# N-gram embedding gathers unrolled in a straight line, with indices read from the id table, and the id computation reordered before them

## The edit

The loop over blocks becomes a straight line of 96 gathers, which take their offsets from `ids` itself, so that `id_ring`, its copy and the wait on that copy are gone. The order within a block becomes table by table, and block 0 waits for each table's ids by itself. The hash step puts an offset of -(25000-1)/2 ahead of the rounding, so that the rounded quotient is the floor and the two correction operations go. The turned ids of each table land in a PSUM bank of their own. The clears of `gramsT`, `xs`, `veo`, `row`, `seen` and `picks`, which stood ahead of the hash on VectorE, are placed between and behind its three steps.

```diff
--- before.py
+++ after.py
@@ -162,9 +162,8 @@
         tok_f = sb("tok_f", [NT, HALO + P + 2], F32)
         hsh = sb("hsh", [NT, NG, P + 1], F32)
         h_t = sb("h_t", [NT, P + 1], F32)
-        h_q = sb("h_q", [NT, NG, P + 1], F32)
+        h_q = sb("h_q", [NT, P + 1], F32)
         ids = sb("ids", [P, NT, NG], U32)
-        id_ring = sb("id_ring", [P, 2, TPB * NG], U32)
 
 
         grams_mem = sb("grams_mem", [P, 2 * TPB * NG * C], F32)
@@ -360,24 +359,21 @@
                       allow_small_or_imprecise_dtypes=True).then_inc(sem("iotas"), 1)
 
 
-            pool.wait_ge(sem("ids_made"), 1)
-
             def gather(b, u):
 
-                hold(pool, sem(f"grams_in{u}"), 16 * TPB * NG * ((b - u) // 2) if isinstance(b, int)
-                      else 8 * TPB * NG * (b - u))
-                pool.tensor_copy(id_ring[:, u, :].rearrange("p (t n) -> p t n", n=NG),
-                                 ids[:, bass.ds(b * TPB, TPB), :]).then_inc(sem("ids_staged"), 1)
-                hold(pool, sem("ids_staged"), b + 1)
-                hold(pool, sem("grams_used"), b - 1)
-                for t in range(TPB):
-                    for n in range(NG):
-                        k = t * NG + n
+                if b >= 2:
+                    hold(pool, sem(f"grams_in{u}"), 16 * TPB * NG * (b // 2))
+                    hold(pool, sem("grams_used"), b - 1)
+                for n in range(NG):
+                    if b == 0:
+                        hold(pool, sem("ids_made"), n + 1)
+                    for t in range(TPB):
                         pool.indirect_dma_start(grams[:, u, t, n, :], None, emb[n],
-                                                bass.IndirectOffsetOnAxis(ap=id_ring[:, u, k:k + 1], axis=0))\
+                                                bass.IndirectOffsetOnAxis(ap=ids[:, b * TPB + t, n:n + 1], axis=0))\
                             .then_inc(sem(f"grams_in{u}"), 16)
 
-            steps(pool, 0, 2, 7, 2, B - 1, gather)
+            for b in range(B):
+                gather(b, b % 2)
 
 
             pool.wait_ge(sem("pads_in"), 16)
@@ -445,10 +441,9 @@
         def _(pe):
 
             pe.wait_ge(sem("ident_made"), 1)
-            pe.wait_ge(sem("hashed"), 1)
             for n in range(NG):
-                last = pe.transpose(bank[0][:, n * NT:(n + 1) * NT], hsh[:, n, 1:], ident[0:NT, 0:NT])
-            last.then_inc(sem("ids_turned"), 1)
+                pe.wait_ge(sem("hashed"), n + 1)
+                pe.transpose(bank[5 + n][:, 0:NT], hsh[:, n, 1:], ident[0:NT, 0:NT]).then_inc(sem("ids_turned"), 1)
             pe.wait_ge(sem("wemb_in"), 16)
             for n in range(NG):
                 last = pe.transpose(bank[1][:, n * C:(n + 1) * C], wemb[:, n * C:(n + 1) * C], ident[:, :])
@@ -864,12 +859,6 @@
             dve.memset(onesf[:, :], 1.0)
             dve.memset(eps[:, :], EPS)
             dve.memset(four[:, :], CAP)
-            dve.memset(gramsT[:, :, :, :], 0.0)
-            dve.memset(xs[:, :, :, :], 1.0)
-            dve.memset(veo[:, :, :, :, :], 0.0)
-            dve.memset(row[:, :, :, :], 0.0)
-            dve.memset(seen[:, :, :, :], 0.0)
-            chain(dve.memset(picks[:, :, :, :], 0.0))
             dve.wait_ge(sem("tok_in"), 48)
             chain(dve.tensor_copy(tok_f[:, :], tok_i[:, :]))
 
@@ -877,24 +866,32 @@
 
 
                 n = dst.shape[-1]
-                t, q = h_t[:, 0:n], h_q[:, 0, 0:n]
+                t, q = h_t[:, 0:n], h_q[:, 0:n]
                 token = tok_f[:, HALO + P + j - n:HALO + P + j]
                 chain(dve.scalar_tensor_tensor(out=t, in0=h, scalar=float(VOCAB), in1=token, op0=ALU.mult, op1=ALU.add))
-                chain(dve.tensor_scalar(q, t, 1.0 / HASHED, BIG, ALU.mult, ALU.add))
-                chain(dve.tensor_scalar(q, q, -BIG, -float(HASHED), ALU.add, ALU.mult))
-                chain(dve.tensor_tensor(dst, t, q, ALU.add))
+                chain(dve.tensor_scalar(q, t, -(HASHED - 1) / 2, 1.0 / HASHED, ALU.add, ALU.mult))
+                chain(dve.tensor_scalar(q, q, BIG, -BIG, ALU.add, ALU.add))
+                chain(dve.scalar_tensor_tensor(out=dst, in0=q, scalar=-float(HASHED), in1=t, op0=ALU.mult, op1=ALU.add))
+                dve.sem_inc(sem("hashed"), 1)
+
+            def take_ids(n):
+
+                dve.wait_ge(sem("ids_turned"), n + 1)
+                dve.tensor_copy(ids[:, :, n], bank[5 + n][:, 0:NT]).then_inc(sem("ids_made"), 1)
 
 
             push(hsh[:, 0, :], tok_f[:, HALO - 2:HALO - 2 + P + 1], 0)
+            dve.memset(xs[:, :, :, :], 1.0)
+            dve.memset(seen[:, :, :, :], 0.0)
+            take_ids(0)
             push(hsh[:, 1, :], hsh[:, 0, :], 1)
+            dve.memset(veo[:, :, :, :, :], 0.0)
+            dve.memset(picks[:, :, :, :], 0.0)
+            take_ids(1)
             push(hsh[:, 2, 1:], hsh[:, 1, 0:P], 1)
-
-            chain(dve.tensor_scalar(h_q[:, :, 1:], hsh[:, :, 1:], 0.0, float(HASHED), ALU.is_lt, ALU.mult))
-            chain(dve.tensor_tensor(hsh[:, :, 1:], hsh[:, :, 1:], h_q[:, :, 1:], ALU.add))
-            dve.sem_inc(sem("hashed"), 1)
-            dve.wait_ge(sem("ids_turned"), 1)
-            dve.tensor_copy(ids[:, :, :].rearrange("p t n -> p n t"),
-                            bank[0][:, 0:NG * NT].rearrange("p (n t) -> p n t", n=NG)).then_inc(sem("ids_made"), 1)
+            dve.memset(row[:, :, :, :], 0.0)
+            take_ids(2)
+            chain(dve.memset(gramsT[:, :, :, :], 0.0))
 
             dve.wait_ge(sem("ident_made"), 1)
             dve.tensor_copy(identb[:, :], ident[:, :]).then_inc(sem("identb_made"), 1)
```

## The computation

```python
x = randint((16, 256), 0, 64)                 # 4096 tokens of 6 bits
# 1. n-gram embedding, n = 2, 3, 4, one table of 25000 x 128 floats each
h = 0
for j in range(n):
    h = (h * 64 + x[:, j:j + L]) % 25000
emb_n = table_n[h]                            # 128 floats for each token
h1 = concat(emb_2, emb_3, emb_4) @ proj_w.T + proj_b       # (16, 256, 128)
# 2. spiking attention on layernorm(h1); its normalisation takes the mean
#    and variance of q, k and v over ALL tokens
h2 = h1 + attention(layernorm(h1))
# 3. mixture of 32 experts, the best two for each token
out = h2 + experts(layernorm(h2))
```

## Where the time went without the edit

| what | value |
|---|---|
| time, median of 3 runs | 491.6 us |
| span of the profiled execution | 489.5 us |
| GpSimd busy | 287.2 us (59%) |
| TensorE busy, matmul | 355.7 us (73%) |
| VectorE busy | 301.5 us (62%) |
| embedding gathers L376 | 96, 92.4 us busy, 963 ns mean; idle before them 38.2 us |
| median time from a gather's issue to its landing | 2.6 us |
| first hash step (four operations, L882 to L885) | 5.26 to 6.36 us |
| the two correction operations, L892 and L893 | 0.41 and 0.55 us |
| last embedding gather starts | 143.63 us |
| first sum over all tokens read (L997) | 154.08 us |

### Profiler output for the unedited kernel

One profiled execution on the slowest core, in us unless ns is written; L12 is line 12 of the kernel. 1 busy time (PEld: TensorE's weight loads), 2 busy tenths in 40 slices (PEclk: granted clock), 3 DMA queues, 4 the chain that ended last, 5 costly groups with the idle time before them and its releaser, 6 DMA issues. The chain is left out here.

```text
span 489.5 us, 12195 instructions
## 1 busy us (share of the span) xinstructions
PE 355.7 (73%) x2936; PEld 293.4 (60%) x2937; DVE 301.5 (62%) x1312; ACT 238.6 (49%) x581; POOL 287.2 (59%) x354
## 2 busy tenths in 40 slices
PE   1126455554557989999998835999999999999300
PEld 1125454454554546666665512999999999999200
DVE  7622323232333588999998561777777777777297
ACT  0121121212122289888897323677777777777100
POOL 1777767776750012687888774366666566666461
PEclk9996755566688799999999556899999999999755
DMA  2153535354549000011111111233222222210194
GB/s 54 47 173 113 170 114 176 113 166 120 155 133 242 2 1 2 23 47 41 35 39 45 52 50 50 71 95 93 82 79 81 77 81 83 65 41 12 40 359 117
DMA packets 52968, 43.27 MB, mean 88 GB/s; under 512 B 7606, under 2 KB 49346, under 8 KB 52942
## 3 DMA queue, kind: packets, MB, share of 16 engines
q1 hardware_dynamic: 40558, 26.03, 19.1%
q0 software_dynamic: 8160, 14.84, 9.4%
q10 hardware_dynamic: 4224, 2.10, 1.5%
HBM read 30.15 MB, written 14.81 MB: 92 GB/s over the span
## 5 line engine op out<-in xcount | busy, mean ns | idle before, releaser
L421 POOL DMA_INDIRECT results<-row_mem,pair_i x95 | 93.3, 982 | 67.3 <-issue 51.8
L376 POOL DMA_INDIRECT grams_mem<-in_L_tok_emb,id_ring x96 | 92.4, 963 | 38.2 <-issue 24.4
L676 PE MATMUL bank<-row_mem,att_mem 128*128 128x128 f32 x760 | 101.9, 278 | 0.0
L676 PEld LDWEIGHTS bank<-row_mem,att_mem 128*128 128x128 f32 x760 | 93.9, 194 | 0.1
L1195 DVE SCALAR_TENSOR_TENSOR gramsT_mem<-bank,att_mem,gramsT_mem 128x128 f32<-128x128 f32 x190 | 57.9, 346 | 41.9 <-ACT gramsT_mem L827 38.5
L827 ACT ACTIVATE gramsT_mem<-bank,att_mem 128x128 f32<-128x128 f32 x190 | 59.3, 363 | 49.3 <-PE bank L676 49.3
L412 POOL DMA_INDIRECT regions<-row_mem,slot x64 | 63.0, 985 | 18.9 <-issue 15.2
L486 PE MATMUL bank<-ident,grams_mem 128*128 128x128 f32 x96 | 23.8, 419 | 61.9 <-DMA grams_mem<-in_L_tok_emb,id_ring 61.9
L690 PE MATMUL bank<-wd,gramsT_mem 128*128 x380 | 63.3, 289 | 0.0
L835 ACT ACTIVATE att_mem<-wgu_mem 128x516 f32 x95 | 60.0, 631 | 0.5 <-issue 0.4
L486 PEld LDWEIGHTS bank<-ident,grams_mem 128*128 128x128 f32 x96 | 17.8, 216 | 65.5 <-DMA grams_mem<-in_L_tok_emb,id_ring 42.0
(11 more groups left out here) (241 smaller groups left out, 633.3 us busy)
## 6 DMA issues: line engine op xcount, KB each, us to landing
grams_mem<-regions SPq DMA_DIRECT2D x95, 66.0 KB, 1.8
wgu_mem<-in_L_ffn_Wg SPq DMA_DIRECT2D x16, 256.0 KB
wgu_mem<-in_L_ffn_Wu SPq DMA_DIRECT2D x16, 256.0 KB
wd<-in_L_ffn_Wd SPq DMA_DIRECT2D x16, 256.0 KB
wgu_mem<-results SPq DMA_DIRECT2D x8, 512.0 KB, 7.5
regions<-pad_row SPq DMA_DIRECT2D x1, 2112.0 KB, 11.6
out_h<-h_all ACTq DMA_DIRECT2D x8, 256.0 KB, 2.6
grams_mem<-in_L_tok_emb,id_ring POOLq DMA_INDIRECT x96, 2.6
```

Source lines behind the costliest of these rows:

```text
L376: pool.indirect_dma_start(grams[:, u, t, n, :], None, emb[n], bass.IndirectOffsetOnAxis(ap=id_ring[:, u, k:k + 1], axis=0))\
L421: pool.indirect_dma_start(results, bass.IndirectOffsetOnAxis(ap=pair_i[:, u, :], axis=0), yy[:, u % YR, :], None, bounds_check=NPAIR - 1, ...
L676: last = pe.matmul(bank[u % 2][:, c * P:(c + 1) * P], wr[:, u % WR, c * P:(c + 1) * P], xgT[:, u % 2, :], start=True, stop=True)
```

## On the chip

The edit saved 3.3% of the run time.

The changed kernel takes 475.37 us (median of four runs, 474.07 to 475.82) against 491.31 us for the kernel before in the same comparison: a ratio of 0.9673, with a 95% interval of 0.964 to 0.9705, so 15.9 us less. The prediction was 477.8 us with a range of 473.5 to 483.5.

A forecast was written before the change was run, and what follows sets the result against it. GpSimd's issue of 96 gathers was taken to bound the kernel until 144.6 us. An earlier start (6.3 us) plus cheaper block changes (8 us) gave 14.3 us, less perhaps half a us: 477.8 us, range 473.5 to 483.5.

The forecast's parts named there:

- Both terms: Gather stage: an earlier start gains 6.3 us, cheaper changes of block 6 to 10 us, likeliest 8; sum 14.3 us.
- the start: Kernel start: tokens near 4 us, first gather near 6.8 instead of 11.91, block 2 near 22.6 instead of 28.94.
- What bounds the stage: Until 144.6 us: GpSimd issuing 96 gathers binds; ending that stage earlier should move everything behind it.
- what two waits cost at a change of block: At 13 later block changes: two holds leave 0.35 to 0.6 us instead of 1.05 to 1.1, saving likeliest 8 us.
- The premise behind that: Before block 2: VectorE's setup moves about 1.3 us later behind spread clears, so TensorE's first turn stays about 21.29 us.
- What was given back: Behind the gather stage: perhaps half a us of the gain lost, TensorE work and expert tiles being unchanged.
- The way to the other side: 84 written-out gathers: fetching or decoding might add 0.25 us each, losing 21 us, time 498 us; chance of slower 0.04.

## Looking back

### Why the prediction was right

It forecast 13.8 us off and 15.9 us came off. The mechanism held in the main: an earlier first gather and cheaper changes of block both moved the end of the gather stage. Both terms were sized low, and the start was close in part by luck.

**What bounds the stage: held.** GpSimd issues 96 gathers at one per 1.256 us, and everything behind them waits, since attention needs a sum over all tokens. The last gather starts 17.27 us earlier, the sum is read 16.41 us earlier, and the profiled span is 16.2 us shorter (489.5 to 473.3).

**Main cause: the copy of the ids and the wait for its completion at each change of block.** Before, each block copied its ids (0.20 us) and then stood 0.77 to 0.94 us until the next gather. Afterwards there are 0.30 us, as between any two gathers. With the new gathers alone in the kernel before, the last gather started 12.98 us earlier and the time was 479.98 us. With the copy and its wait put back into the straight line, the gap was 0.83 us again and the time 484.89 us; from block 2's first gather to the last there were 113.45 us, against 104.25 us without them and 114.69 us in the loop. So 9.2 us of this stretch are the copy and its wait, and of the other 1.2 us the loop has about 0.5. In the time, the copy and its wait are 9.5 of the 15.9 us (484.89 against 475.37), and the earlier first gather is most of the rest. With the same copy kept but issued one gather earlier, so that nothing waited right behind it, the time was 475.9 us, level with the changed kernel. The Trainium skill says in "GPSIMD Engine Reference", section 2.1 Instruction dispatch, that a GpSimd instruction's completion holds back what waits on its semaphore and not the next GpSimd instruction. The trace agrees: a gather starts 0.16 us behind a copy that it does not wait for and 0.83 us behind one that it does.

**What stays open in it.** Each of these waits is a wait followed by a nop. The ids that VectorE writes released the first gather after 0.94 us where it waited in this form, and after 0.29 us where a plain wait stood. So it is not shown how much of the 0.83 us is the copy's completion coming back and how much is the form of the wait, nor that it matters that copy and gather share an engine. No run tried a plain wait behind the copy.

**The step that missed: what two waits cost at a change of block.** The prediction took 0.35 to 0.6 us in place of 1.05 to 1.1, that is 0.45 to 0.75 us saved, and so 8 us from 13 later changes. The two holds (each a wait followed by a nop), already met, cost nothing beyond the 0.30 us of issue, and the stretch from block 2's first gather to the last shrank by 10.44 us (114.69 to 104.25), 0.80 us for each change, which is more than the upper end. The prediction had a clue in hand and still took more: later in the kernel before, a transfer of GpSimd (at 207.11 us) stands behind two holds and starts 0.16 us after this copy, for which it does not wait:

```profile
206.65 0.30 POOL L406 COPY lg_all<-lg 128x80 f32<-128x80 f32 x1
```

**The start: right in kind, 0.5 us low, and close by misses that cancel.** The first gather was put at 6.8 us and came at 6.39. The tokens were taken to land near 4 us and were there at 3.20; the way from them to the first gather was put at 2.8 us and took 3.19. Block 2 was put at 22.6 us and started at 22.11, 6.8 us earlier than before where 6.3 were forecast. The premise behind that did not hold. The prediction left TensorE's first turn at about 21.3 us, because VectorE's setup would end 1.3 us later behind the spread clears. The setup did end later, by 0.8 us (its last copy ahead of the turn starts at 19.70 us, 18.91 before), and did hold that turn, but no later than 19.80 us. In the kernel before, the turn had waited for gathered rows and not for the setup, so it had room to come forward by 1.5 us:

```profile
21.32 1.51 PE L486 MATMUL bank<-ident,grams_mem 128*128 128x128 f32 x6 [2.52 <-DMA grams_mem<-in_L_tok_emb,id_ring]
```

From the turn's start to block 2's first gather the changed kernel took 2.31 us. By that, a turn at 21.3 us would have put block 2 at 23.6 us and not at 22.6 (an estimate from these rows), and the gain at 5.3 us. As it was, block 2 waited for its buffer only 0.17 us beyond the usual gap.

**Where the 5.52 us of the earlier first gather come from.** The gathers alone, without a copy ahead of them, bring it from 11.91 to 10.97 us. The reordered hash and clears, with block 0 still waiting for all three tables, bring it only to 10.70 us. The ids are all there 0.92 us earlier by them (9.76 us, 10.68 with the gathers alone), but the gather starts 0.94 us behind them in place of 0.29, where a hold has taken the place of the plain wait. Starting on the first table brings it to 6.39 us: 4.31 of the 5.52 us, and 3.6 us of the time (479.01 against 475.37). The offset floor and the moved clears were not tried one by one.

**What was given back: 1.1 us by the profiled spans where 0.5 was allowed.** 0.86 us goes before the sum over tokens. About half of it goes where VectorE meets the last block while still in the chain of the one before, and 0.38 us in a longer gap ahead of the last layer norm statistics, whose cause is not shown. The rest of the path to the end takes 0.2 us more.

**The way to the other side did not come.** Fetching 84 more written-out gathers could have made each longer. From block 2 to the last they take 0.95 us with 0.30 us of issue, as in the loop.

### What to carry to other kernels

When an engine that issues transfers is the bound, look at what stands between its last transfer of one block and the first of the next. A tiny preparing instruction is nearly free, and a wait for its completion right behind it is not; prepare one step ahead, so that the wait is met when the engine reaches it, or read from the place where the data already is. When several tables feed the same queue, let the first start as soon as its own inputs are there, and put clears that nobody needs yet into the waits.

### What the runs showed of the hardware

- On GpSimd two waits with a nop each that are already met cost nothing between two indirect gathers: 0.30 us of idle with them and without. A hold for the completion of a 128x6 copy on the same engine took 0.77 us of idle (one hold behind the copy) to 0.83 us (two; 0.90 us at every second change in the loop), against 0.16 us without that wait.
- Not met on arrival, a hold was dear for another engine's work too: the first gather started 0.94 us after VectorE had written the ids where it waited with a hold, and 0.29 us after with a plain wait. The two kernels differ in more than this (VectorE writes the ids in one piece of 96 columns or in three of 32), so the nop's share is argued and not shown.
- An indirect gather of 128 rows of 512 bytes is issued every 1.256 us when its offsets come from `ids` (96 per partition). With the tables in this order the median gather takes 944 ns from the ring (12 per partition) and 952 ns from `ids`, so packing the ids brings 0.008 us each; in the kernel before, with the loop and the other order of the tables, it took 955 ns from the ring.
- A gather lands 2.8 us after its issue by the median (2.6 before; at least 2.4 and up to 4.0 in both), although the next is issued after 1.256 us. The Trainium skill, "DMA: Bandwidth & Descriptors", section Anatomy of one DMA, puts the fixed part of such a transfer at about 2.0 us; with its 436 GB/s, 64 KB would take 2.15 us, an estimate from that page. The traces show somewhat more, and their number decides.
- The DMA share in the window 22 to 120 us rose from 0.48 to 0.57 and the rate from 144 to 165 GB/s; the median gather did not grow longer with it (952 ns, 955 before).
